# Two attention layers with group norms on one core: the second front's values issued by GpSimd, its row bias for two heads at once, its weights and moments moved into the first output stage, the residual loaded later

## The diff under test

Five edits, all in or around the second front:

- the second front's weights, `share` and moments move into the output stage of layer 0. SP loads both behind the loads of unit 2. In units 3 to 8 ACT does one more pass each over a third of the weights (three times the scaling, three times the high part), between the high part of the next unit and this unit's evictions; GpSimd then takes the low part of all of them in one instruction. DVE takes the moments of unit u-2 between the product and the low part of unit u; the last two units' follow after the last add;
- GpSimd issues the store of each value tile itself, behind its own subtraction; SP doesn't any more;
- a row-bias group is 4 matmuls of 192 columns instead of 8 of 96: one product takes both heads of a row, the partition half now stands for the upper or lower 24 rows instead of for the head. An item's row bias is stored with 8 transfers of 216 KB instead of 4 of 432 KB. The column bias stays;
- SP doesn't wait any more for the weights' low part before it loads the first q;
- the residual `x` of the last phase is loaded in stages 12, 13 and 14 of the attention, a third in each, instead of at its start.

```diff
@@ front, layer 1: groups of row bias
+    HALF = TOK // 2
+    GR = GQ // 2
     def placed(lo, g):
         n, at = g // NG, g % NG
         if n % 2 == 0:
+            buf = slot[:, n % 2, lo].rearrange("p (i n) -> p i n", i=2 * B)
+            return buf[:, :, at * GR * SIDE:(at + 1) * GR * SIDE]
...
-                for at in range(at0, at0 + GQ):
+                for i in range(GR if axis == 0 else GQ):
                     for half in range(2):
...
+                        if axis == 0:
+                            at = half * SIDE // 2 + g % NG * GR + i
+                            dst = bank.rearrange("p (i g x) -> p i g x", g=GR, x=SIDE)[:, :, i]
+                            src = q[0:3 * D, pair % 2].rearrange("p h b n -> p (h b) n")[:, :, at * SIDE:(at + 1) * SIDE]
@@ front, SP
                         if axis == 0:
-                            sp.dma_start(dram["row_bias"][h, lo * SIDE:(lo + 1) * SIDE], src) \
-                                .then_inc(slot_stored[n % 2], 16)
+                            src = rows.rearrange("p (h b n) -> p h b n", h=2, b=B)
+                            for i in range(2):
+                                dst = dram["row_bias"][2 * pair + i, lo * SIDE:(lo + 1) * SIDE]
+                                sp.dma_start(dst[:, :, half * HALF:(half + 1) * HALF], src[:, i]) \
+                                    .then_inc(slot_stored[n % 2], 16)
...
             for j, (b, tile) in enumerate(v_tiles):
                 after(slot_of_v(j))
-                if layer == 1:
-                    sp.wait_ge(v_low_ready, j + 1)
-                    sp.dma_start(dram["values1"][b * TILES + tile], v_out[:, j % 3]).then_inc(v_stored[j % 3], 16)
@@ front, GpSimd
                 nc.gpsimd.tensor_tensor(lo, v_full[0:p, j % 3, :].rearrange("p (h d) -> p h d", d=D), hi,
                                         ALU.subtract).then_inc(v_low_ready, 1)
+                if layer == 1:
+                    pool.wait_ge(v_low_ready, j + 1)
+                    pool.dma_start(dram["values1"][b * TILES + tile], v_out[:, j % 3]).then_inc(v_stored[j % 3], 16)
@@ mix, SP
             load(1)
             load(2)
+            sp.dma_start(given.share[:, :, :], dram["share"]).then_inc(given.share_in, 16)
+            sp.dma_start(w_next[:, :, :], dram["w1"].rearrange("(t p) n -> p t n", p=128)).then_inc(given.w_in, 16)
@@ mix, GpSimd
+            pool.wait_ge(given.w_steps, 2 * CT)
+            nc.gpsimd.tensor_tensor(given.w_lo[:, :, :], w_next[:, :, :], given.w_hi[:, :, :],
+                                    ALU.subtract).then_inc(given.w_lo_ready, 1)
@@ mix, DVE
+            def moments(u):
+                dve.wait_ge(added, u + 1)
+                for t in range(CT):
+                    nc.vector.bn_stats(given.stats[:, t * UNITS + u, :], x[:, t, u * UNIT:(u + 1) * UNIT])
...
                 nc.vector.tensor_tensor(normed[:, :, :], factor[:, 0:CT, 0:UNIT], heads[:, u % 3],
                                         ALU.mult).then_inc(normed_ready, 1)
+                if u >= 2:
+                    moments(u - 2)
                 dve.wait_ge(normed_hi_ready, u + 1)
...
+            moments(UNITS - 2)
+            moments(UNITS - 1)
@@ mix, ACT
             for u in range(UNITS):
                 if u + 1 < UNITS:
                     high(u + 1)
+                part = u - W_FROM
+                if 0 <= part < CT:
+                    act.wait_ge(given.w_in, 16)
+                    nc.scalar.activation(w_next[:, part], w_next[:, part], ACT.Identity,
+                                         scale=W_SCALE).then_inc(given.w_steps, 1)
+                elif CT <= part < 2 * CT:
+                    act.wait_ge(given.w_steps, CT)
+                    nc.scalar.activation(given.w_hi[:, part - CT], w_next[:, part - CT],
+                                         ACT.Identity).then_inc(given.w_steps, 1)
@@ attention_full, SP
-            for t in range(CT):
-                sp.dma_start(x[:, t, 0:ALL], dram["x1"][t * 128:(t + 1) * 128]).then_inc(x_in, 16)
-
...
+                if n >= STAGES // 2 and n - STAGES // 2 < CT:
+                    t = n - STAGES // 2
+                    sp.dma_start(x[:, t, 0:ALL], dram["x1"][t * 128:(t + 1) * 128]).then_inc(x_in, 16)
```

More of the change, by code:

```diff
@@ L138, in split_halves, with next_front, sem, front @@
     return halves[:, 0::2], halves[:, 1::2]
-def front(nc, ctx, x, values, layer, dram, sem):
+@dataclass
+class NextFront:
+    w_hi: object
+    w_lo: object
+    share: object
+    stats: object
+    w_in: object
+    w_steps: object
+    w_lo_ready: object
+    share_in: object
+def next_front(nc, ctx):
+    def sem(name):
+        return ctx.enter_context(nc.semaphore(name))
+    return NextFront(
+        w_hi=ctx.enter_context(nc.sbuf_tensor("w_hi1", [128, CT, 3 * C], F16)),
+        w_lo=ctx.enter_context(nc.sbuf_tensor("w_lo1", [128, CT, 3 * C], F16)),
+        share=ctx.enter_context(nc.sbuf_tensor("share1", [128, CT, C], F32)),
+        stats=ctx.enter_context(nc.sbuf_tensor("stats1", [128, CT * B * NA, 6], F32)),
+        w_in=sem("w_in1"), w_steps=sem("w_steps1"), w_lo_ready=sem("w_lo_ready1"), share_in=sem("share_in1"))
+def front(nc, ctx, x, values, given, layer, dram, sem):
     regs = REGS if layer == 0 else 0
@@ L146, in front @@
     THIRD = TOK // 3
[L147 to L148 removed]
     if layer == 0:
+        w_hi = ctx.enter_context(nc.sbuf_tensor("w_hi0", [128, CT, 3 * C], F16))
+        w_lo = ctx.enter_context(nc.sbuf_tensor("w_lo0", [128, CT, 3 * C], F16))
+        share = ctx.enter_context(nc.sbuf_tensor("share0", [128, CT, C], F32))
+        stats = ctx.enter_context(nc.sbuf_tensor("stats0", [128, CT * B * NA, 6], F32))
         w = ctx.enter_context(nc.sbuf_tensor("w0", [128, CT, 3 * C], F32))
@@ L566, in link @@
                 dve.wait_ge(chain, steps[0])
-            for i in range(CT * B):
-                t, b = i // B, i % B
-                if layer == 0:
+            if layer == 0:
+                for i in range(CT * B):
+                    t, b = i // B, i % B
                     dve.wait_ge(x_in[i], 16)
-                for a in range(NA):
-                    at = b * TOK + a * UNIT
-                    last = nc.vector.bn_stats(stats[:, i * NA + a, :], x[:, t, at:at + UNIT])
-            link(last)
+                    for a in range(NA):
+                        at = b * TOK + a * UNIT
+                        last = nc.vector.bn_stats(stats[:, i * NA + a, :], x[:, t, at:at + UNIT])
+                link(last)
             for i in range(CT * B):
@@ L1221, in _, with mix @@
             each_stage(pool, stage)
-def mix(nc, ctx, x, layer, dram, sem):
+def mix(nc, ctx, x, given, layer, dram, sem):
     w = ctx.enter_context(nc.sbuf_tensor(f"ow{layer}", [128, CT, C], F32))
@@ L2125, in build @@
             values = first.enter_context(nc.sbuf_tensor("values", [128, HEADS, B * TILES + 1, VW], F16))
-            phase(front, x, values, 0)
+            phase(front, x, values, None, 0)
             phase(attention, x, values, 0)
-            phase(mix, x, 0)
-        phase(front, x, None, 1)
+        with ExitStack() as second:
+            given = next_front(nc, second)
+            phase(mix, x, given, 0)
+            phase(front, x, None, given, 1)
         with ExitStack() as last:
```

56 lines of the change are left out of this document (29 added, 27 removed).

## The computation

```python
x = x + layer0(_gn(x))      # 7x7 neighbourhood attention plus 16 register tokens
x = x + layer1(_gn(x))      # full attention with relative row and column bias

# layer1
qkv = einsum('bhwc,oc->bhwo', x, qkv_w) + qkv_b
q = q * scale
attn = einsum('bqd,bkd->bqk', q, k)
rel_h = einsum('bhwc,hkc->bhwk', r_q, Rh)      # row bias: 48 values for each query
rel_w = einsum('bhwc,wkc->bhwk', r_q, Rw)      # column bias: 48 values for each query
attn = softmax(attn + rel_h[..., :, None] + rel_w[..., None, :])
out = einsum('bqk,bkd->bqd', attn, v) @ proj_w.T + proj_b
```

## The kernel as it stood

| | us |
|---|---|
| median of 3 runs | 3109.53 (3108.02 to 3112.55) |
| the profiled execution, its own time | 3099.69 |
| its span, first to last instruction | 3097.9 |
| PE busy | 2837.3 (92%) |
| DVE busy | 2449.2 (79%) |
| ACT busy | 2027.2 (65%) |
| GpSimd busy | 1745.6 (56%) |
| mean granted TensorE clock | 0.958 of full |

### One profiled run, no edit

The page is one execution under the profiler, slowest core; times in us unless marked ns, Lnnn a source line. Parts: engine busy times, 40 slices in busy tenths (PEclk is TensorE's granted clock), DMA queues, the critical chain, the costliest instruction groups (busy, mean ns, idle before and its releaser), DMA issues. The chain is left out here.

```text
span 3097.9 us, 84223 instructions
## 1 busy us (share of the span) xinstructions
PE 2837.3 (92%) x34200; PEld 1850.5 (60%) x34200; DVE 2449.2 (79%) x5315; ACT 2027.2 (65%) x3866; POOL 1745.6 (56%) x1441
## 2 busy tenths in 40 slices
PE   4895999997769975899999999999999999999988
PEld 2453677774334532566666666666666666666655
DVE  6754788885776633799999989999999999998976
ACT  3333666665434432677777777777777777777776
POOL 3452555553030021577777777777777777777773
PEclk9997999998969986899999999999999999999999
DMA  3425555555707766522233332332222222222215
GB/s 148 160 94 132 138 140 139 138 140 146 248 31 207 213 156 143 148 54 53 54 59 65 64 60 56 59 63 54 54 53 54 54 54 53 54 54 53 54 39 162
DMA packets 219847, 302.00 MB, mean 97 GB/s; under 512 B 134394, under 2 KB 172884, under 8 KB 213972
## 3 DMA queue, kind: packets, MB, share of 16 engines
q1 hardware_dynamic: 219460, 296.62, 39.3%
HBM read 196.56 MB, written 92.64 MB: 93 GB/s over the span
## 5 line engine op out<-in xcount | busy, mean ns | idle before, releaser
L1849 POOL TENSOR_TENSOR fprob_low<-fprob 128x768 f16<-128x768 f32 x864 | 1252.5, 1471 | 499.5 <-ACT fprob L1805 499.5
L1805 ACT ACTIVATE fprob<-fscores 128x768 f32<-128x768 f32 x1296 | 1048.5, 809 | 255.2 <-PE fscores L1682 214.7
L1870 DVE TENSOR_REDUCE fpart_max<-fmax_acc 128x1 f32<-128x384 f32 x1728 | 919.1, 557 | 193.4 <-PE fmax_acc L1653 154.0
L1653 PE MATMUL fmax_acc<-fk_m,fq_m 128*128 128x384 f16 x2592 | 845.6, 327 | 30.8 <-DMA fident<-in_ident 27.6
L1680 PE MATMUL fscores<-fq_a,fk_a 128*128 128x384 f16 x2592 | 841.9, 325 | 10.1 <-DMA fk_m<-in_one_m 10.1
L1682 PE MATMUL fscores<-fq_b,fk_b 97*128 97x384 f16 x2592 | 847.0, 327 | 0.0
L1707 PE MATMUL fout_acc<-fv,fprob 128*128 128x65 f16 x7776 | 610.3, 191 | 5.4 <-POOL fprob_low L1849 3.5
L1708 PE MATMUL fout_acc<-fv,fprob_low 128*128 128x33 f16 x7776 | 593.3, 178 | 2.0 <-issue 2.0
L1707 PEld LDWEIGHTS fout_acc<-fv,fprob 128*128 128x128 bf16 x7776 | 540.8, 97 | 84.2 <-POOL fprob_low L1849 5.6
L1708 PEld LDWEIGHTS fout_acc<-fv,fprob_low 128*128 128x128 f16 x7776 | 486.2, 96 | 79.0 <-issue 2.0
L1849 DVE TENSOR_TENSOR fprob_low<-fprob 128x768 f16<-128x768 f32 x432 | 436.7, 1011 | 6.9 <-ACT fprob L1805 6.9
(11 more groups left out here) (138 smaller groups left out, 4279.6 us busy)
## 6 DMA issues: line engine op xcount, KB each, us to landing
q_a<-q_hi SPq DMA_DIRECT2D x48, 432.0 KB, 5.8
fq_a<-q_hi SPq DMA_DIRECT2D x48, 432.0 KB, 7.7
q_a<-q_lo SPq DMA_DIRECT2D x24, 432.0 KB, 7.4
row_bias<-bias_slot SPq DMA_DIRECT2D x24, 432.0 KB, 6.9
col_bias<-bias_slot SPq DMA_DIRECT2D x72, 144.0 KB, 4.4
fq_a<-q_lo SPq DMA_DIRECT2D x24, 432.0 KB, 8.6
fq_a<-col_bias SPq DMA_DIRECT2D x24, 432.0 KB, 16.7
fq_b<-row_bias SPq DMA_DIRECT2D x24, 432.0 KB, 5.8
```

Source lines behind the costliest of these rows:

```text
L1653: nc.tensor.matmul(max_acc[:, piece_bank(g, u, j), 0:PIECE], q_m[:, b, tile * 128:(tile + 1) * 128], k_m[:, b, piece * PIECE:(piece + 1) * ...
L1805: nc.scalar.activation(prob[:, (n * STEPS + k) % RING, :].rearrange("p (j n) -> p j n", j=2), scores[:, 2 * (k % 2):2 * (k % 2) + 2, 0:UNI ...
L1849: engine.tensor_tensor(prob_low[:, slot, :], prob[:, slot, :], prob[:, slot, :].bitcast(BF16)[:, 1::2], ALU.subtract).then_inc(done, 1)
L1870: nc.vector.reduce_max(part_max[:, u % 2, j // PIECES, j % PIECES:j % PIECES + 1], max_acc[:, piece_bank(g, u, j), 0:PIECE], axis=AX.X).th ...
```

## On the chip

New time over old: 0.9886, so faster.

Changed kernel 3075.09 us, median of 4 runs (3067.45 to 3076.39); kernel before on the same chip 3108.78, 4 runs (3106.14 to 3112.55). Ratio 0.9886, 95% interval 0.987 to 0.9902: 1.1% faster. Forecast: 3073.3, range 3054 to 3093.

What follows compares the result with a forecast made beforehand. Bounds by stage: DVE-ACT chain (output stage), DVE (second front's start), PE (q and k blocks), ACT's waits for values' transfers (value tiles). Terms sum to -36.2 us; from the 3109.53 median that gives 3073.3, range 3054 to 3093.

Steps and rivals of the forecast that it cites:

- Moments: Second front's start: 36 moments leave, -16.65 us; in the output stage they fill DVE's idle time and cost 0.
- Copy: Second front's start: DVE's copy of six numbers falls from 3.60 to 0.17 us once GpSimd's subtraction is gone, -3.43.
- Weight passes: Output stage, units 3 to 8: six ACT passes lie on the unit's chain, 1.07 us each, +6.4.
- Subtraction: Output stage: unit 8's DVE add waits for GpSimd's whole 6.72 us instruction, as two-SBUF-input instructions exclude each other, +5.7.
- PE at the low clock: Output stage: after running dry some 7 us, PE does some 14 matmuls at half the clock, about +2.1.
- Values: Value tiles: GpSimd's issue removes ACT's 53.9 us of waits; floor -28.3, less 4 us of new stalls, -24.3.
- the floor: Value tiles without waits: time PE and the ACT-DVE-ACT ring set, plus last column-bias issue, landing and barrier; -28.3 us.
- Row bias: Groups of two heads in one product: at most 0.1 us a group goes, in 42 groups; half taken, -2.
- Residual: Start of second attention: PE's 10.15 us wait for the last constants shortens with the residual loaded later; -4, bounds 0 and -10.15.
- No exclusion: Output stage: GpSimd's subtraction runs beside DVE's adds, the 7.8 us goes, total 3065.5; chance 0.20.
- The stall changes its cause: Value tiles: transfers share busy DMA engines with bias stores, half of the 53.9 us waits stays, total 3091.6; chance 0.19.
- GpSimd as the bound: Value tiles: GpSimd's issue blocks it, slower than before; 3134.6 at 4.0 us of issue; chance 0.06 with mild forms.

Runs made afterwards that it cites:

- the kernel with the weights there: Changed kernel with the second front's weights loaded and split in that front again, moments staying in the output stage; 3072.88 us, ratio 0.9892.
- the constant in two: Changed kernel with the constant of 97 rows loaded as 96 rows and one; 3067.31 us, ratio 0.9861.
- the held loads: Changed kernel in which SP waits until all constants have landed before issuing the second stage's loads; 3070.66 us, ratio 0.9875.
- the row bias head by head: Changed kernel with 16 row-bias products of 96 columns a group again and half as many stores; 3078.25 us, ratio 0.9906.
- the fourth buffer: Changed kernel with passes behind evictions, subtraction in three pieces, 97-row constant in two, and four value buffers instead of three; 3044.67 us, ratio 0.9803.

## Afterwards

### Why the prediction was right, and where it was wrong

**Moments.** -16.65 was right to 0.01, and so was the cover: an ordinary unit keeps its period, and without the moments the stage is 0.5 shorter at most. The two units' moments behind the last add (2.85 us) lie in the barrier's wait, as forecast: 0.64 of it is left.

**Copy.** -3.43 forecast, -3.42 measured.

**Weight passes.** +6.4 forecast, +6.3 measured, and shown by moving them: the units fall back by the same 1.05 each.

**Subtraction.** +5.7 forecast, 5.41 measured (6.77 - 1.36). The exclusion is shown: cut into pieces that fit beside other work, GpSimd does the same and VectorE doesn't wait. A rule of shared bandwidth would have lengthened the product and the moments beside each piece; they stay at 1.35 and 1.47. The start of the second front in the kernel with the weights there adds a case that I had not put in: a normalisation with one tensor in SBUF also waited. The trace of the kernel before had it already: single normalisations at 873.98 and 878.18 take 2.15 and 2.25 us instead of 0.68, both beside a GpSimd subtraction. The Trainium skill, "SBUF — State Buffer", section "SBUF: two separate sides", names for the lock both two SBUF inputs and VectorE's two-port modes; the 6.70 instead of 1.86 us agrees with the second, if this form runs in such a mode. No row names the mode; that this form takes 0.68 us for 768 columns, and VectorE's subtraction of as many from two tensors 1.02, fits it.

**PE at the low clock.** +2.1 forecast, +0.7 on the path in this profile (14.48 to 15.19 from the product of unit 10 to the last add). PE's first matmul after the gap was at 0.50 as expected, but ten ran slow instead of 14, and the tail of the unit hid part. Three of the kernels above with the same output stage (the constant in two, the held loads, the row bias head by head) take 16.6 us there, with 18 or 19 slow matmuls: 2.1 more than before, which is the forecast. The others with that stage take 15.1 to 15.2. So the term is 0.6 to 2.1, and which of them a profile shows is not set by the change. The same goes for two costs that I had not put in: 1.2 us in the first unit, and about 2 in a q block at 921 to 925, which is the +1.9 between the mean and the value tiles, the row bias's -0.2 taken off. Kernels with the same code up to there show each of them or don't, as said behind the table. That block starts with 24 slow matmuls in the changed kernel and with 11 in the kernel before.

**Values.** -24.3 forecast, -27.1 measured. The floor was added up wrong by 1.0: 1171.4 + 9.33 + 4.9 is 1185.6 and not 1184.6, so by its own terms the floor is -27.2. (A smaller slip goes the other way: eleven tiles at 2.45 and two at 2.0 are 31.0 and not 31.5.) Term by term, from the first tile's high half: SP's last column-bias stores begin after 92.8 us (95.5 forecast), their issue takes 11.9 (9.33), landing and barrier 5.15 (4.9), 109.9 in all against 109.7. So the floor was reached by two errors that cancel, and that is luck. The term that was mis-sized is the 4 us of stalls: they cost ScalarE 13.1 us and the path next to nothing, since the fourth buffer takes nearly all of them away and the stores begin only 0.2 sooner. What the fourth buffer wins, 1.75 in one profile, is at the end. Up to 1.4 of the 27.1 may be the row bias, which is not shown.

**Row bias.** -2 forecast in the q and k blocks, -0.2 measured. The failed step is "at most 0.1 a group goes": for two groups, sixteen products of 96 columns take 0.53 and eight of 192 take 0.52. It's the number of columns that sets PE's time there, and not the number of products.

**The first q load.** That SP no longer waits for the weights' low part was given no term, and needs none: the part was done at 859.61 before, and the first q load goes at 935.3 in both kernels.

**Residual.** -4 forecast, +5.1 measured: the step that failed outright. "The DMA is busy in this stretch, share 0.86, but the residual stands behind the constants in the queue. Bounds 0 and -10.15" took the residual, behind the constants, for the only thing that could slow them, and zero for the worst case. PE in fact waited for one slow transfer, for 8.5 us even with nothing behind it, and moving the residual away drew the next stage's loads into its place, which slowed it more. The error is that I never asked what would stand there next: an entry that is taken out of a queue is replaced by the one behind it.

The errors of the terms are -2.8 in the values, +9.1 in the residual, +1.8 in the row bias, -0.3 in the subtraction, +1.9 in the clock (0.7 + 1.2 + 2.1 against 2.1), -0.1 in the passes, +9.6 in all. The code that was not touched gave +4.3 and -3.7. That makes -36.2 + 9.6 + 0.6 = -26.0, the 25.9 of the two profiles. The medians differ by 33.7, nearer to the forecast; part of that nearness is luck. The runs bear out the terms of the moments, the copy, the passes and the subtraction, and the values within 3 us. The miss of 9.1 in the residual hardly shows in the medians only because the values gave 2.8 more and the medians differ by 7.8 more than the two profiled executions do.

**Rivals.** No exclusion: refuted. The stall changes its cause: no, 13.1 of 53.9 us stay. GpSimd as the bound: it issues in 0.56 and has 1.75 us of work a tile with its wait, under the period of 2.45. That the wait was for DMA engines and not for the queue: refuted by giving SP the values back.

### What to carry to other kernels

When work is moved onto an engine that idles, put it behind what others wait for, not ahead of it, and cut a long GpSimd instruction to the length of VectorE's work that it doesn't hold up; here that took away the whole 12.4 us that the work cost (the other 1.2 of the 13.6 come and go with the same code). When a transfer is taken out of a queue, ask what moves up into its place, and look first at why the wait is there at all: a load of 97 rows was worth more than the reordering around it. Where a ring of buffers stalls because its stores stand behind others in a queue, issue them from a second engine; here that was worth 27 us although each store landed later. And before a difference of 1 or 2 us is put down to a change, look for it in other kernels that share the code.

### What was not expected of the hardware

- A load of 97 rows cost PE 3.35 us of waiting as 96 rows and one, and 8.5 to 16.2 as one transfer, by what stood behind it in the same queue. Its packets took 8.0 to 14.6 us one behind the other, and 1.8 us in two parts with up to 16 open at once.
- Sixteen products of 96 columns and eight of 192 both take 0.52 to 0.53 us.
- VectorE's normalisation with one SBUF tensor waited for GpSimd (6.70 instead of 1.86 us for three), its moments with one SBUF tensor did not (1.47 for three beside a GpSimd piece).
- PE's return to the full clock differed between kernels with the same code: 9 to 19 slow matmuls after the same gap of 4.5 us, and 10.6 to 11.8 us for the same first unit.
- Transfers issued by GpSimd land after 4.8 us in the median where SP's landed after 3.2, and the stage is 27 us faster all the same.
- The kernel's untouched first part differs by up to 14 us between the profiles of near-identical kernels. What sets this stayed open.
